# Half-size gather rings, and experts and last stage in one block, in a graph-plus-expert kernel

## The edit

The ring constant goes from 32 tiles to 16, so `hbuf` holds 8 pairs in place of 16, and `ix` is copied in halves of 8 tiles in place of 16. `number` gets a wait for landed pairs. The blocks of the expert and the last stage become one; the buffers of both live together, and the third output buffer uses the memory of `w1_sb`. GpSimd's loop over expert tiles sends tile k's output before it gathers four tiles ahead, where it gathered first. ScalarE makes the first shares, waits for the sends of the real tiles and issues the first loads of the last stage, which SyncE issued at the start of the old block. The other lines of the last stage are moved into functions and are otherwise the same.

```diff
-    GR = 32
+    GR = 16
...
                 def number(i, h):
+
+                    if not (isinstance(i, int) and i == 0):
+                        await_turn(dve, pair_in, i, PR, -PR // 2 * (1 - h))
                     v.tensor_copy(ix[:, h * HALF:(h + 1) * HALF], dst_i[:, ds(i * GR + h * HALF, HALF)]).then_inc(ix_set, 1)
...
-        o = [sb(f"o{q}", [P, WB, D], fp32) for q in range(RO)]
+        assert WB * D <= 2 * NB * F
+
+        o = [sb(f"o{q}", [P, WB, D], fp32) for q in range(RO - 1)] + [w1_sb[:].rearrange("p q b f -> p (q b f)")[:, 0:WB * D].rearrange("p (w d) -> p w d", d=D)]
...
+        def load(engine, t):
+            q = t % 2
+            for k, (to, there) in enumerate(((ya[q], ya_in[q]), (yb[q], yb_in[q]))):
+                engine.dma_start(to[:], y_dram[t * WB * P + k * NP:(t + 1) * WB * P + k * NP, :].rearrange("(w p) d -> p w d", p=P)).then_inc(there, 16)
...
+        def last_scalar(act, tiles):
...
+            share(0)
+
+            for k in range(AH):
+                act.wait_ge(y_sent[k], ((tiles + (AH - 1 - k)) >> 2) * 16)
+
+            for to, k in ((ya[0], 0), (yb[0], 1)):
+                act.dma_start(to[:, 0:EARLY, :], y_dram[k * NP:EARLY * P + k * NP, :].rearrange("(w p) d -> p w d", p=P)).then_inc(early_in, 16)
+            for to, k, there in ((ya[0], 0, ya_in[0]), (yb[0], 1, yb_in[0])):
+                act.dma_start(to[:, EARLY:WB, :], y_dram[EARLY * P + k * NP:WB * P + k * NP, :].rearrange("(w p) d -> p w d", p=P)).then_inc(there, 16)
+            load(act, 1)
...
             @block.gpsimd
...
                 with pool.Fori(0, fours) as i:
                     for k in range(AH):
-                        pool.wait_ge(numbers_set, i * AH + (AH + k + 1))
-                        pool.wait_ge(rows_set, i * AH + (k + 1))
-                        pool.sem_inc(pool_steps, 1)
-                        gather(k)
                         pool.wait_ge(y_ready, i * AH + (k + 2))
                         pool.sem_inc(pool_steps, 1)
                         pool.indirect_dma_start(y_dram, bass.IndirectOffsetOnAxis(ap=to_i[:, k:k + 1], axis=0), y_sb[:, k % 2, :], None).then_inc(y_sent[k], 16)
+                        pool.wait_ge(numbers_set, i * AH + (AH + k + 1))
+                        pool.wait_ge(rows_set, i * AH + (k + 1))
+                        pool.sem_inc(pool_steps, 1)
+                        gather(k)
+                last_gpsimd(pool)
```

More of the change, by code:

```diff
@@ L1244, in nothing @@
             pass
+        ya = [sb(f"ya{q}", [P, WB, D], fp32) for q in range(2)]
+        yb = [sb(f"yb{q}", [P, WB, D], fp32) for q in range(2)]
+        RO = 3
+        assert WB * D <= 2 * NB * F
+        o = [sb(f"o{q}", [P, WB, D], fp32) for q in range(RO - 1)] + [w1_sb[:].rearrange("p q b f -> p (q b f)")[:, 0:WB * D].rearrange("p (w d) -> p w d", d=D)]
+        shares = sb("shares", [P, WB, 2, P], fp32)
+        stats3 = sb("stats3", [P, WB, 6], fp32)
+        mv3 = sb("mv3", [P, WB, 2], fp32)
@@ new lines, in gnn_moe_kernel @@
+        std3 = sb("std3", [P, WB], fp32)
+        rs3 = sb("rs3", [P, WB], fp32)
+        sh3 = sb("sh3", [P, WB], fp32)
+        assert (WT - 1) % RO == 0
+        HALVES = [(0, WB // 2 + 1), (WB // 2 + 1, WB // 2)]
+        LATE = 2
+        EARLY = 3
+        early_in = sem("early_in")
+        ya_in = [sem(f"ya_in{q}") for q in range(2)]
+        yb_in = [sem(f"yb_in{q}") for q in range(2)]
+        shares_ready = sem("shares_ready")
+        y_summed = sem("y_summed")
+        o_added = sem("o_added")
@@ new lines, in gnn_moe_kernel, with summed @@
+        mv3_ready = sem("mv3_ready")
+        std3_ready = sem("std3_ready")
+        norm3_ready = sem("norm3_ready")
+        yn_ready = sem("yn_ready")
+        last_ready = sem("last_ready")
+        scaled = sem("scaled")
+        late_scaled = sem("late_scaled")
+        out_ready = sem("out_ready")
+        out_sent = [sem(f"out_sent{q}") for q in range(RO)]
+        last_own = sem("last_own")
+        def summed(w):
+            return bk[w % 8][:, 0:D]
+        def load(engine, t):
+            q = t % 2
+            for k, (to, there) in enumerate(((ya[q], ya_in[q]), (yb[q], yb_in[q]))):
+                engine.dma_start(to[:], y_dram[t * WB * P + k * NP:(t + 1) * WB * P + k * NP, :].rearrange("(w p) d -> p w d", p=P)).then_inc(there, 16)
@@ new lines, in last_sync @@
+        def last_sync(sp):
+            for t in range(-1, WT - 1):
+                if 0 <= t + 1 < WT - 2:
+                    sp.wait_ge(y_summed, (t + 2) * WB)
+                    load(sp, t + 3)
+                for k, (w, n) in enumerate(HALVES if t >= 0 else []):
+                    sp.wait_ge(out_ready, t * 2 + (k + 1))
+                    sp.dma_start(out[(t * WB + w) * P:(t * WB + w + n) * P, :].rearrange("(w p) d -> p w d", p=P),
+                                 o[t % RO][:, w:w + n, :]).then_inc(out_sent[t % RO], 16)
+            w0 = (WT - 1) * WB
+            sp.wait_ge(out_ready, 2 * WT - 1)
+            sp.dma_start(out[w0 * P:(w0 + LATE) * P, :].rearrange("(w p) d -> p w d", p=P), o[0][:, 0:LATE, :]).then_inc(out_sent[0], 16)
+            sp.wait_ge(last_ready, 1)
+            sp.dma_start(out[(w0 + LATE) * P:(NW - 1) * P, :].rearrange("(w p) d -> p w d", p=P), o[0][:, LATE:WB - 1, :]).then_inc(out_sent[0], 16)
+            sp.dma_start(out[(NW - 1) * P:N, :], o[0][0:LASTW, WB - 1, :]).then_inc(out_sent[0], 16)
+            sp.wait_ge(out_sent[0], 32 * ((WT - 1) // RO) + 48)
+            for q in range(1, RO):
+                sp.wait_ge(out_sent[q], 32 * (WT // RO))
@@ new lines, in last_tensor @@
+        def last_tensor(pe):
+            for t in range(WT):
+                q = t % 2
+                for j in range(WB):
+                    w = t * WB + j
+                    if w == 0:
+                        pe.wait_ge(early_in, 32)
+                    elif j == 0 or w == EARLY:
+                        pe.wait_ge(ya_in[q], 16 * (t // 2 + 1))
+                        pe.wait_ge(yb_in[q], 16 * (t // 2 + 1))
+                    pe.wait_ge(shares_ready, w + 1)
+                    if w >= 8:
+                        pe.wait_ge(o_added, w - 7)
+                    nc.tensor.matmul(summed(w), shares[:, j, 0, :], ya[q][:, j, :], start=True, stop=False)
+                    nc.tensor.matmul(summed(w), shares[:, j, 1, :], yb[q][:, j, :], start=False, stop=True).then_inc(y_summed, 1)
@@ new lines, in last_scalar, with share @@
+        def last_scalar(act, tiles):
+            def share(t):
+                for j in range(WB):
+                    w = t * WB + j
+                    if t > 0:
+                        act.wait_ge(y_summed, w - WB + 1)
+                    act.activation(shares[:, j, 0, :], ident[:], ACT.Copy, scale=first_w[:, w:w + 1])
+                    act.activation(shares[:, j, 1, :], ident[:], ACT.Copy, scale=second_w[:, w:w + 1]).then_inc(shares_ready, 1)
+            share(0)
[6 more added lines that the diff above has]
+            load(act, 1)
+            for t in range(WT):
+                q = t % RO
+                if t + 1 < WT:
+                    share(t + 1)
+                act.wait_ge(mv3_ready, t + 1)
+                act.activation(std3[:], mv3[:, :, 1], ACT.Sqrt, bias=eps[:]).then_inc(std3_ready, 1)
+                act.wait_ge(norm3_ready, t + 1)
+                for j in range(WB):
+                    act.activation(o[q][:, j, :], o[q][:, j, :], ACT.Identity, bias=sh3[:, j:j + 1], scale=rs3[:, j:j + 1]).then_inc(yn_ready, 1)
@@ new lines, in last_gpsimd @@
+        def last_gpsimd(pool):
+            for t in range(WT - 1):
+                for k, (w, n) in enumerate(HALVES):
+                    here = o[t % RO][:, w:w + n, :]
+                    pool.wait_ge(scaled, t * 2 + (k + 1))
+                    pool.tensor_tensor(here, here, x1[:, t * WB + w:t * WB + w + n, :], ALU.add).then_inc(out_ready, 1)
+            here = o[0][:, 0:LATE, :]
+            pool.wait_ge(yn_ready, (WT - 1) * WB + LATE)
+            pool.tensor_tensor(here, here, gamma_b[:, None, :].to_broadcast([P, LATE, D]), ALU.mult).then_inc(late_scaled, 1)
+            pool.wait_ge(late_scaled, 1)
+            pool.tensor_tensor(here, here, x1[:, NW - WB:NW - WB + LATE, :], ALU.add).then_inc(out_ready, 1)
@@ new lines, in last_vector, with scale, stats @@
+        def last_vector(dve):
+            link = Chain(dve, last_own)
+            v = nc.vector
+            def scale(t):
+                for k, (w, n) in enumerate(HALVES):
+                    here = o[t % RO][:, w:w + n, :]
+                    dve.wait_ge(yn_ready, t * WB + w + n)
+                    v.tensor_tensor(here, here, gamma_b[:, None, :].to_broadcast([P, n, D]), ALU.mult).then_inc(scaled, 1)
+            def stats(t, j):
+                dve.wait_ge(o_added, t * WB + j + 1)
+                return v.bn_stats(stats3[:, j, :], o[t % RO][:, j, :])
+            for t in range(WT):
+                if t >= RO:
```

(84 more changed lines are left out.)

## The computation

```python
# stage A: gather rows of the normalised x by edge, weight, sum by destination
h    = einsum('nd,od->no', layernorm(x), W)
x    = x + segment_sum(edge_weight[:, None] * h[dst], src, num_segments=N)
# stage B: experts
z    = layernorm(x)
top2, idx = top_k(z @ gate_w + gate_b, 2);  w = softmax(top2)
y    = z + sum_k w[k] * (relu(z @ w1[idx_k] + b1[idx_k]) @ w2[idx_k] + b2[idx_k])
out  = x + layernorm(y) * gamma + beta
```

## Baseline

| what | value |
|---|---|
| time, median of 3 runs | 2045.07 us (2043.45 to 2046.96) |
| profiled execution, its own time | 2046.17 us |
| its span in the trace | 2044.2 us |
| mean granted TensorE clock | 0.85 |
| PE busy | 1467.5 us (72%) |
| POOL busy | 1143.2 us (56%) |
| DVE busy | 954.2 us (47%) |
| ACT busy | 634.9 us (31%) |
| window 386 to 1440 us | PE busy 769.5, DVE 344.3, ACT 99.4, POOL 797.8 us; clock 0.82 |

### Profiler output for the unedited kernel

One profiled execution on the slowest core, in us unless ns is written; L12 is line 12 of the kernel. 1 busy time (PEld: TensorE's weight loads), 2 busy tenths in 40 slices (PEclk: granted clock), 3 DMA queues, 4 the chain that ended last, 5 costly groups with the idle time before them and its releaser, 6 DMA issues. The chain is left out here.

```text
span 2044.2 us, 33643 instructions
## 1 busy us (share of the span) xinstructions
PE 1467.5 (72%) x7822; PEld 1156.2 (57%) x7823; DVE 954.2 (47%) x2240; ACT 634.9 (31%) x1710; POOL 1143.2 (56%) x1156
## 2 busy tenths in 40 slices
PE   7006988467676777777777777777169999989954
PEld 4006888244454545545545454544159999978843
DVE  8999999323333232332333333233653333333347
ACT  4634998000010100100101010100545544434455
POOL 1001443477777777777777777777125555544425
PEclk9558999588888887888888888788589999999977
DMA  5102000233333333333333333333542222253366
GB/s 176 36 18 74 6 7 6 65 104 103 104 104 103 105 103 104 104 103 104 104 104 104 104 104 104 103 105 102 147 151 70 71 88 88 91 164 106 106 199 202
DMA packets 107299, 201.64 MB, mean 99 GB/s; under 512 B 19972, under 2 KB 68731, under 8 KB 107128
## 3 DMA queue, kind: packets, MB, share of 16 engines
q0 software_dynamic: 52672, 139.93, 23.1%
q1 hardware_dynamic: 43384, 46.50, 7.0%
q10 hardware_dynamic: 11200, 14.68, 2.2%
HBM read 165.17 MB, written 35.86 MB: 98 GB/s over the span
## 5 line engine op out<-in xcount | busy, mean ns | idle before, releaser
L831 POOL DMA_INDIRECT hbuf<-xn_rows,ix x832 | 797.8, 959 | 273.0 <-issue 234.3
L874 PE MATMUL bank<-hbuf,picks 128*128 x2032 | 655.7, 463 | 283.7 <-SPq L819 283.0
L874 PEld LDWEIGHTS bank<-hbuf,picks 128*128 128x128 f32 x2032 | 415.3, 223 | 503.9 <-issue 449.5
L857 DVE TENSOR_SCALAR picks<-iota_two,marks 128x256 f32<-128x256 f32 x832 | 334.4, 445 | 699.1 <-PE bank L874 685.5
L940 ACT ACTIVATE agg<-bank 128x256 f32<-128x256 f32 x49 | 18.8, 384 | 875.4 <-PE bank L874 875.4
L384 POOL DMA_INDIRECT edge_groups<-work,dest_i x56 | 80.7, 1441 | 279.4 <-DVE work L608 266.6
L745 PE MATMUL bank<-work 128*128 128x192 bf16 x1568 | 145.5, 249 | 115.7 <-DVE work L601 115.7
L1338 PEld LDWEIGHTS bank<-rowsT,w_sb 128*128 128x128 f32 x1744 | 212.2, 193 | 28.9 <-issue 24.1
L1338 PE MATMUL bank<-rowsT,w_sb 128*128 128x128 f32 x1744 | 215.6, 277 | 17.8 <-issue 17.8
L1348 PE MATMUL bank<-w_sb,hT 128*128 128x256 f32 x872 | 206.8, 380 | 0.0
L1280 POOL DMA_INDIRECT expert_out<-y_sb,to_i x112 | 111.1, 992 | 168.6 <-DVE y_sb L1382 158.7
(11 more groups left out here) (250 smaller groups left out, 1378.4 us busy)
## 6 DMA issues: line engine op xcount, KB each, us to landing
w_sb<-in_L_ffn_w_dram ACTq DMA_DIRECT2D x28, 512.0 KB, 4.9
hbuf<-xn_rows,ix POOLq DMA_INDIRECT x832, 2.8
xn_rows<-xn SPq DMA_DIRECT2D x11, 896.0 KB, 4.0
x<-in_x_dram SPq DMA_DIRECT2D x6, 896.0 KB, 11.0
ya<-expert_out SPq DMA_DIRECT2D x6, 896.0 KB, 6.8
yb<-expert_out SPq DMA_DIRECT2D x6, 896.0 KB, 8.8
out_dram<-o SPq DMA_DIRECT2D x7, 512.0 KB, 3.2
xn_rows<-x SPq DMA_DIRECT2D x3, 896.0 KB, 4.0
```

The source lines that it names most:

```text
L831: pool.indirect_dma_start(hbuf[:, 1 + j, k, :], None, xn_dram, bass.IndirectOffsetOnAxis(ap=ix[:, 2 * j + k:2 * j + k + 1], axis=0)).then_ ...
L857: s = v.tensor_scalar(picks[:, j % 2, k, :], iota_two[:], marks[:, 0, 2 * j + k:2 * j + k + 1], marks[:, 1, 2 * j + k:2 * j + k + 1], ALU. ...
L874: m = nc.tensor.matmul(bk[q][:, 0:D], picks[:, j, k, q * P:(q + 1) * P], hbuf[:, ds(place + j, 1), k, :].rearrange("p s d -> p (s d)"), st ...
```

## Timing with the edit

Run time went up by 5.0%.

The changed kernel takes 2147.39 us (median of 8 runs, 2142.96 to 2154.45) against 2045.27 us before (8 runs): a ratio of 1.050, 95% interval 1.0485 to 1.0515. The profiled execution has a span of 2143.3 us, 99.1 us more than before.

A forecast was written before the change was run, and what follows sets the result against it. The prediction took GpSimd to bound the gather stage, with stalls at window ends from the shorter lead of the row-number copies. Its sum was 2045 + 110 - 9 = 2146 us, with a range of 2085 to 2200.

The forecast's parts named there:

- GpSimd bounds the gather, and the number copies have lost their lead: Gather stage: GpSimd sets the pace; pair m+4's numbers wait for TensorE to finish pair m, before at eight pairs' distance.
- the steady state: Gather away from window ends: numbers ready about 5.4 us after pair m's second gather, wanted at 8.8 us, so it fits.
- The size, 48 window ends at 2.3 us, 110 us: Gather: every second window end loses 3.8 us, the others about 1 us; 48 at about 2.3 us add 110 us.
- Slots, the number of gathers and the added wait: Gather stage: the added wait for landed pairs is already met and gathers stay at 832; no time added for these.
- The last stage, 9 us off: End of the experts: first load need not wait for three padding sends, 8 us earlier; with sending first, 9 us off.
- The smaller part of the term: End of the experts: sending a tile's output before gathering gives about 1 us more.
- The clock: Gather's window ends: a TensorE clock that falls with more idle time would lengthen them; no size given.
- The way to the other side, 2036 us: Gather: lag rarely meets a gating pair, GpSimd never runs dry, only overlap counts; about 2036 us; faster by over 0.2%: 0.06.

## Afterwards

### Why the kernel became slower, and the prediction held

The main cause of the 5% is the shorter lead of the row-number copies in the gather. GpSimd, which issues one 0.96 us gather every 1.26 us, sets the pace there, and it now runs dry at window ends: 48 gaps, in sum 114.3 us above the usual 0.30 us. With the merged block and only this lead shortened (copies of 8 tiles, in a ring of 32 with its full memory) the kernel took 2145.3 us, against 2038.4 us with copies of 16 tiles; with the ring and the memory of the change, but the copies one pair earlier, 2044.4 us.

**GpSimd bounds the gather, and the number copies have lost their lead.** The prediction said that the numbers for pair m+4 can be copied only after TensorE has finished pair m, where the distance used to be eight pairs, and that this fits in the steady state but not at a window's end, where TensorE keeps two pairs for a second use. The trace after shows just this: a pair first used at 693.36 is used again at 700.37, the copy comes at 702.24, and the gather at 703.27 starts 4.37 us after the end of the one before it. For the steady state the prediction had the numbers ready 5.4 us after the second gather of pair m and wanted after 8.8 us; in the trace after they are ready after 5.2 to 6.2 us, median 5.3 (two of the 55 half rings without a wait have 7.8 and 7.9). Every gap stands at the start of a half ring or one gather after it.

**The size, 48 window ends at 2.3 us, 110 us.** Measured: 48 gaps at 2.4 us, and the gather stretch 111.2 us longer (the gathers themselves were 3 us shorter in sum). The prediction put a window end whose first held pair is the one that the copy waits for at 3.8 us, every second window, and the others at 1 us. Each window end of the trace after can be laid beside the gather that it delays: 24 are of the first kind and delay it by 3.5 us on average, and 24 are of the second and delay it by 1.0 us on average (four of these by 0.1 us or less). The two kinds come in runs of four to six windows and not in turn. So the split was right as well as the sum, with three errors that nearly cancel. First, the prediction's own two prices average 2.4 us, which makes 115 us; it went on with 2.3. Second, it left out GpSimd's reaction, 0.86 to 0.87 us from the end of the copy to the gather in all 44 gaps at a half ring's start; against that, it took a long window end as its measure. This row of the trace before shows the second use of its pair:

```profile
712.24 1.89 PE L874 MATMUL bank<-hbuf,picks 128*128 x8
```

From the pair's second gather at 701.90 to that use pass 10.3 us; over the 24 window ends of the first kind in the trace after it is 9.4 us on average. Third, it did not foresee the four gaps one gather after the start of a half ring, 6.6 us together. That these cancel is luck; that half of the window ends lose some 3.5 us and the other half some 1 us is not.

**Slots, the number of gathers and the added wait cost nothing.** The prediction took the added wait as met and the number of gathers as unchanged, and gave none of the three a price. With the merged block, turns of 32 tiles and copies of 16, the kernel took 2039.5 us with 8 pairs of memory and 2038.4 with 16. The gathers stayed at 832. The added wait brought no gap at the ring of 32. At 16 it was not taken out, but the kernel with copies of 8 tiles in a ring of 32 does not have it and shows the same stalls.

**The last stage, 9 us off.** The reason was right: ScalarE need not wait for three padding sends. From the last expert output to the first matmul of the last stage 18.0 us became 9.3. The smaller part of the term, 1 us for sending before gathering, measured 0.5: the last real send starts 1.4 us after the end of VectorE's addition before, and 0.9 us after it now. As a gain in time the term was somewhat too large: with the block merged and the ring left at 32 the kernel was 6.3 us faster (ratio 0.9966, 95% interval 0.9953 to 0.9978). In that kernel's trace the last stage itself took 84.0 us in place of 82.2, so part is given back; what takes it was not tested. The parts add up: 108.3 us for the ring of 16 without the merged block and -6.3 us for the merged block without the ring of 16 make 102.0 us, and the whole change costs 102.1 us.

**The clock.** The prediction named a TensorE clock that falls and lengthens the window ends as a possible extra. The clock did fall: the granted clock over the gather went from 0.82 (386 to 1440 us) to 0.75 (386 to 1550 us), between the levels of 1.2 and 2.4 GHz, and the mean matmul on gathered rows rose from 463 to 512 ns. TensorE had the same matmuls to do in a stretch 111 us longer; it was idle before those matmuls for 311.1 us in place of 283.7. With the copies one pair earlier the clock over the gather was 0.81 again, so its fall comes and goes with the stalls. The Trainium skill, in "TensorE: Matmul & The Clock Gate", section "What's actually happening", says that the throttled state is the default and activity releases it; the direction here agrees. But the window ends did not grow: from the first to the second use of a window end's first pair it took 6.7 us on average before and 6.4 us after. The gather needed no term for the clock: the 48 gaps account for the loss.

**The way to the other side, 2036 us.** The prediction's rival asked for window ends that rarely fall on a pair that the copy waits for. At this lead they do: 44 of the 48 window ends leave a gap. With 2.5 us more lead, seven do.

**Left open.** Four of the 48 gaps stand one gather after the start of a half ring and are 1.6 us each above the usual; the earlier copies leave two such gaps. They stand at gathers 113, 313, 513 and 713 (counted from 0), 200 apart; with copies of 8 tiles in a ring of 32 there are five, 168 apart. Such even steps point to the program's order rather than to the windows, but the kernel before has none. The releaser given is "issue" for some and TensorE's matmul for others, and nothing here settles their cause. The three kernels with turns of 16 tiles reach the expert stage 2 to 3 us sooner after the last gather than those with 32 (68.1 to 69.0 against 70.8 to 71.3 us); that was not tested either.

### What to carry to other kernels

A ring's size often sets two things at once: how much data can be in flight, and how early the producer gets its addresses. Count the lead of each control copy in steps of the producer's pace, and compare it with the longest lag of the slowest consumer, not with the steady state. Here the steady state leaves about 3.4 us of room (the numbers are ready after some 5.4 us and wanted after 8.8), and a window's end holds the copy up by 6.4 us on average and 7.6 at most. When memory has to shrink, shrink the data slots and keep the long lead of the small control tile: here 8 pairs in place of 16 cost nothing that shows (2039.5 against 2038.4 us), and one pair of lead is worth 105 us of stalls.

### What the runs showed of the hardware

- The GpSimd gather's busy time ends long before its rows are there: 0.96 us busy, 2.7 to 2.8 us to landing. The Trainium skill, in "Perfetto Trace Analysis", section "DMA Instruction — SWDGE (GPSIMD)", says that the profiler ends such an instruction when its descriptors are written, not when the data has moved; these rows agree. Landing counted from the start of the instruction fits both stages: the first load of the last stage follows the start of the last real send by 2.8 us.
- A GpSimd gather that had to wait started 0.87 us after the end of the copy it waited for (702.40 to 703.27, and 0.86 to 0.87 us in all 44 gaps at the start of a half ring), against 0.30 us between gathers that did not wait. The reaction of the producer belongs in the lead.
